# A graph network on one core: layer 1's source rows fetched in eight pieces, with the first piece's comparisons and the reductions of the result placed elsewhere

### What is the reference?

```python
# x, src, dst, edge_attr are inputs; x has passed layer 0 and a layer norm
h = gelu(x @ W_pre + b_pre)
msg = h[src] * edge_attr
aggr = segment_sum(msg, dst)
x1 = x + aggr
y = gelu(gelu(x1 @ W1 + b1) @ W2 + b2)
out = layernorm(x + x1 + y)
```

### What does the change do?

The table goes in eight pieces of 6 or 7 blocks, put behind the window products of the five slots as (0, 1), (2, 3), (4), (5, 6), (7). The comparisons of piece 0 are made on DVE ahead of the group in slot 0 (except in the first round). For this ScalarE turns the source numbers into 16 bits at the end of the round ahead, and they are loaded in slot 0 instead of slot 2. In slot 0 DVE first multiplies the seven gathered tiles, then reduces the first of the five results and multiplies it, and reduces the other four after that.

```diff
-        ERA = NB // PART
+        ERA = 8
+        PIECE = [NB * c // ERA for c in range(ERA + 1)]
...
-        def era(it, u):
-
-            if it is ROUNDS or it is ROUNDS - 1:
-                return range(0)
-            starts = [-(-k * ERA // SLOTS) for k in range(SLOTS + 1)]
-            return range(starts[u], starts[u + 1])
+        def fetching(it):
+
+            return it is not ROUNDS and it is not ROUNDS - 1
+
+        MARKED = ((0, 1), (2, 3), (4,), (5, 6), (7,))
+        FETCHED = MARKED
...
-                    at = ((it + 1) * SLOTS + k) * GE + P * (TILES - 1)
+                    at = ((it + (it is not ROUNDS - 1)) * SLOTS + k) * GE + P * (TILES - 1)
...
-                if u == 2 and len(era(it, u)):
+                if u == 0 and it is not ROUNDS:
                     load_booked_src(it)
...
+            def shorten_src(it):
+
+                act.wait_ge(g_src, 16 * BOOKED * (it + 1))
+                if not first(it):
+                    act.wait_ge(g_hot, it * ERA)
+                act.activation(src16[:, :, 0:ROW3], src_all.rearrange("p (r e) -> p r e", r=3), ACT.Copy)\
+                    .then_inc(g_src16, 1)
...
                 if g is not LAST:
                     feed(g + 1, it + (u + 1) // SLOTS, (u + 1) % SLOTS)
+                if u == SLOTS - 1 and fetching(it):
+                    shorten_src(it + 1)
...
                 if c == 0:
-                    pe.wait_ge(g_out, it + 1)
-                for i in range(PART):
-                    a = c * PART + i
+                    pe.wait_ge(g_out, it * 2 + 1)
+                for i, a in enumerate(range(PIECE[c], PIECE[c + 1])):
...
                 if u == SLOTS - 1:
                     due(pe, it, final)
-                for c in era(it, u):
-                    fetch(it, c)
+                if fetching(it):
+                    for c in FETCHED[u]:
+                        fetch(it, c)
...
-                v.wait_ge(g_done, it * ERA + max(c - HOTS + 1, 0) + 1)
+                if not first(it) or c >= HOTS:
+                    v.wait_ge(g_done, it * ERA + c - HOTS + 2)
...
-            def taken(it):
+            def taken(it, tiles):

                 v.wait_ge(g_done, it * ERA + 1)
-                for t in range(BOOKED):
+                for t in tiles:
                     last = v.tensor_reduce(got[:, t, :], p_got[t].rearrange("p (k d) -> p d k", k=3), AX.X, ALU.add)
                 last.then_inc(g_out, 1)

             def message(g, it, u, ws):
...
+                if u == 0 and fetching(it) and not first(it):
+                    marks(it, 0)
...
-                    if u == 0:
-                        taken(it)
-                    v.wait_ge(g_out, it + 1)
-                    v.tensor_tensor(rows[:, u, cut:TILES * D], got[:, u, :], p_attr[:, cut:TILES * D], ALU.mult)
+                    if u > 0:
+                        v.wait_ge(g_out, it * 2 + 1)
+                        v.tensor_tensor(rows[:, u, cut:TILES * D], got[:, u, :], p_attr[:, cut:TILES * D], ALU.mult)
                 v.wait_ge(e1.rows[u], gathered1(it, u))
-                v.tensor_tensor(rows[:, u, 0:cut], rows[:, u, 0:cut], p_attr[:, 0:cut], ALU.mult).then_inc(e1_msg, 1)
+                product = v.tensor_tensor(rows[:, u, 0:cut], rows[:, u, 0:cut], p_attr[:, 0:cut], ALU.mult)
+                if booked(it, u) and u == 0:
+                    taken(it, range(1))
+                    v.wait_ge(g_out, it * 2)
+                    v.tensor_tensor(rows[:, u, cut:TILES * D], got[:, u, :], p_attr[:, cut:TILES * D], ALU.mult)\
+                        .then_inc(e1_msg, 1)
+                    taken(it, range(1, BOOKED))
+                else:
+                    product.then_inc(e1_msg, 1)
...
-                for c in era(it, u):
-                    (split_and_mark if first(it) else marks)(it, c)
+                if fetching(it):
+                    for c in MARKED[u]:
+                        if first(it):
+                            split_and_mark(it, c)
+                        elif c > 0:
+                            marks(it, c)
```

More of the change, by code:

```diff
@@ L192, in gnn @@
         NB = FULL + 1
-        ERA = NB // PART
+        ERA = 8
+        PIECE = [NB * c // ERA for c in range(ERA + 1)]
         HC = 3 * ROW3
-        assert NB == ERA * PART and HC >= BOOKED * P
+        assert max(b - a for a, b in zip(PIECE, PIECE[1:])) <= PART and ERA % HOTS == 0 and HC >= BOOKED * P
         key_i = sb("key_i", [P, NB], INT32)
@@ L297, in gnn @@
         h_zero = sem("h_zero")
-        h_in = sems("h_in", ERA)
+        h_in = sems("h_in", ERA - 1)
         h_hi = sem("h_hi")
@@ L443, in gathered1, with piece @@
             return 16 * ((TILES - 1) * it + TILES)
-        def era(it, u):
-            if it is ROUNDS or it is ROUNDS - 1:
-                return range(0)
-            starts = [-(-k * ERA // SLOTS) for k in range(SLOTS + 1)]
-            return range(starts[u], starts[u + 1])
+        def fetching(it):
+            return it is not ROUNDS and it is not ROUNDS - 1
+        MARKED = ((0, 1), (2, 3), (4,), (5, 6), (7,))
+        FETCHED = MARKED
+        def piece(c):
+            return slice(PIECE[c], PIECE[c + 1])
         class Steps:
@@ L558, in load_table @@
             def load_table(c):
-                a, b = c * PART, (c + 1) * PART
+                a, b = PIECE[c], PIECE[c + 1]
                 full = min(b, FULL)
+                landed = h_in[min(c, ERA - 2)]
                 sp.dma_start(h32[:, a:full, :], table1[a * P:full * P, :].rearrange("(a p) d -> p a d", p=P))\
-                    .then_inc(h_in[c], 16)
+                    .then_inc(landed, 16)
                 if full < b:
-                    sp.dma_start(h32[0:N - FULL * P, FULL, :], table1[FULL * P:N, :]).then_inc(h_in[c], 16)
+                    sp.dma_start(h32[0:N - FULL * P, FULL, :], table1[FULL * P:N, :]).then_inc(landed, 16)
             plain = load_edges(e1, True)
@@ L776, in feed @@
                 act.activation(p_attr, attr[:, u, :], ACT.Copy).then_inc(e1_fed, 1)
-            def ahead(g, it, u, ws):
[L779 to L784, removed]
-                if first(it):
-                    for c in era(it, u):
-                        piece = slice(c * PART, (c + 1) * PART)
-                        act.wait_ge(h_in[c], 16 if c < ERA - 1 else 32)
-                        act.activation(tab[:, piece, 0, :], h32[:, piece, :], ACT.Copy).then_inc(h_hi, 1)
+            def shorten_src(it):
[4 more added lines that the diff above has]
+                    .then_inc(g_src16, 1)
+            def ahead(g, it, u, ws):
+                if first(it):
+                    if u == 0:
+                        shorten_src(it)
+                    for c in MARKED[u]:
+                        act.wait_ge(h_in[min(c, ERA - 2)], 16 if c < ERA - 2 else 48)
+                        act.activation(tab[:, piece(c), 0, :], h32[:, piece(c), :], ACT.Copy).then_inc(h_hi, 1)
                         act.wait_ge(h_rest, c + 1)
-                        act.activation(tab[:, piece, 1, :], h32[:, piece, :], ACT.Copy).then_inc(h_mid, 1)
+                        act.activation(tab[:, piece(c), 1, :], h32[:, piece(c), :], ACT.Copy).then_inc(h_mid, 1)
                 if g is not LAST:
                     feed(g + 1, it + (u + 1) // SLOTS, (u + 1) % SLOTS)
+                if u == SLOTS - 1 and fetching(it):
+                    shorten_src(it + 1)
             act.sem_inc(e1_msg, 1)
@@ L1265, in split_and_mark @@
             def split_and_mark(it, c):
-                piece = slice(c * PART, (c + 1) * PART)
                 v.wait_ge(h_hi, c + 1)
-                v.tensor_tensor(h32[:, piece, :], h32[:, piece, :], tab[:, piece, 0, :], ALU.subtract).then_inc(h_rest, 1)
+                v.tensor_tensor(h32[:, piece(c), :], h32[:, piece(c), :], tab[:, piece(c), 0, :], ALU.subtract).then_inc(h_rest, 1)
                 marks(it, c)
                 v.wait_ge(h_mid, c + 1)
-                v.tensor_tensor(tab[:, piece, 2, :], h32[:, piece, :], tab[:, piece, 1, :], ALU.subtract).then_inc(h_tab, 1)
-            def taken(it):
+                v.tensor_tensor(tab[:, piece(c), 2, :], h32[:, piece(c), :], tab[:, piece(c), 1, :], ALU.subtract).then_inc(h_tab, 1)
+            def taken(it, tiles):
                 v.wait_ge(g_done, it * ERA + 1)
-                for t in range(BOOKED):
+                for t in tiles:
                     last = v.tensor_reduce(got[:, t, :], p_got[t].rearrange("p (k d) -> p d k", k=3), AX.X, ALU.add)
```

### What did one profiled run look like?

One profiled execution on the slowest core, in us unless ns is written; L12 is line 12 of the kernel. 1 busy time (PEld: TensorE's weight loads), 2 busy tenths in 40 slices (PEclk: granted clock), 3 DMA queues, 4 the chain that ended last, 5 costly groups with the idle time before them and its releaser, 6 DMA issues.

```text
span 5462.3 us, 66528 instructions
## 1 busy us (share of the span) xinstructions
PE 2784.8 (51%) x16652; PEld 2103.2 (39%) x16653; DVE 2435.2 (45%) x6233; ACT 1260.4 (23%) x3759; POOL 2785.7 (51%) x2950
## 2 busy tenths in 40 slices
PE   3322332333333333333347777777776777777776
PEld 2222222222222222222335555555555555555554
DVE  4333333333444444444534544444444555445554
ACT  2222232333333333333410100111101111111111
POOL 4655555556555555555355444444444444444443
PEclk6555555555555555555567787778887788787787
DMA  2111111111111111111132222222222222222221
GB/s 64 34 31 33 31 31 32 33 30 33 31 32 32 32 32 31 32 31 32 31 76 61 60 60 59 60 59 60 61 60 60 59 60 57 59 59 59 56 60 45
DMA packets 350814, 254.00 MB, mean 47 GB/s; under 512 B 253984, under 2 KB 278385, under 8 KB 350554
## 3 DMA queue, kind: packets, MB, share of 16 engines
q0 software_dynamic: 94016, 146.16, 13.1%
q1 hardware_dynamic: 241144, 99.08, 7.9%
q10 hardware_dynamic: 15394, 6.42, 0.5%
HBM read 244.10 MB, written 7.25 MB: 46 GB/s over the span
## 4 chain that ended last, share of the span: by engine, by line
issue 24%; PE 24%; another core or an unknown queue 23%; DVE 18%; ACT 6%; DVEq 4%; ACTq 2%; DMA 0%; POOL 0%; POOLq 0%
PE bank L921 17%; DVE hot L1261 6%; PE bank L907 3%; ACT onehot L675 2%; PE bank L857 2%; DVEq L1077 2%; DVE score L1160 2%; DVE node L1278 1%; DVE score L1144 1%; DVE other L1139 1%; DVE newp L1151 1%; PE bank L853 1%; DVE rows L1295 1%; DVE onehot L1285 1%
## 5 line engine op out<-in xcount | busy, mean ns | idle before, releaser
L623 POOL DMA_INDIRECT rows<-table,src_i x2890 | 2732.5, 945 | 2634.0 <-DMA src_i<-in_src_dram 1730.6
L921 PE MATMUL bank<-node,hot 128*128 128x288 bf16 x9310 | 1528.0, 323 | 498.1 <-issue 441.0
L921 PEld LDWEIGHTS bank<-node,hot 128*128 128x128 bf16 x9310 | 996.9, 110 | 980.9 <-issue 635.5
L857 PE MATMUL bank<-onehot,rows 128*97 128x72 f32 (+1 forms) x3136 | 601.4, 369 | 1222.2 <-ACT onehot L705 997.8
L1261 DVE TENSOR_SCALAR hot<-node,key 128x642 bf16<-128x642 int16 x1862 | 867.4, 540 | 734.7 <-remote 582.9
L857 PEld LDWEIGHTS bank<-onehot,rows 128*97 128x97 f32 x3136 | 545.9, 281 | 1262.7 <-issue 1192.3
L907 PE MATMUL bank<-onehot,rows 128*96 128x72 f32 (+1 forms) x3136 | 396.5, 295 | 241.8 <-DVE acc L1298 187.9
L907 PEld LDWEIGHTS bank<-onehot,rows 128*96 128x96 f32 x3136 | 388.8, 210 | 268.2 <-DVE acc L1298 182.0
L774 ACT ACTIVATE pair<-dst_i 128x8 f32<-128x8 int32 x196 | 35.2, 180 | 1904.3 <-DVE rows L1295 1441.1
L675 ACT ACTIVATE onehot<-iota,far_dst 128x72 f32 (+1 forms) x1568 | 385.2, 328 | 25.0 <-issue 2.2
L1158 DVE TENSOR_TENSOR acc<-acc,bank 97x72 f32 (+1 forms) x196 | 41.9, 214 | 724.0 <-remote 714.2
(11 more groups left out here) (167 smaller groups left out, 2138.7 us busy)
## 6 DMA issues: line engine op xcount, KB each, us to landing
attr<-in_edge_attr_dram SPq DMA_DIRECT2D x190, 336.0 KB
rows<-table,src_i POOLq DMA_INDIRECT x2890
node<-in_src_dram SPq DMA_DIRECT2D x190, 64.0 KB
attr<-in_edge_attr_dram SPq DMA_DIRECT2D x190, 48.0 KB
src_i<-in_src_dram SPq DMA_DIRECT2D x200, 4.0 KB, 2.8
dst_i<-in_dst_dram SPq DMA_DIRECT2D x200, 4.0 KB
src_i<-in_src_dram SPq DMA_DIRECT2D x190, 3.5 KB, 1.6
dst_i<-in_dst_dram SPq DMA_DIRECT2D x190, 3.5 KB
```

The costliest lines, as they stand in the source:

```text
L623: pool.indirect_dma_start(rows[:, u, j * width:(j + 1) * width], None, table, bass.IndirectOffsetOnAxis(ap=src_i[:, u, j:j + 1], axis=0))\
L857: last = pe.matmul(total[:, 0:w], rows0(u)[:, j, 0:D1], wide(weights, w)[:, j, :], start=j == 0, stop=j == TILES - 1)
L921: last = pe.matmul(p_got[t], hot[:, c % HOTS, i, t * P:(t + 1) * P], tab[:, a, :, :].rearrange("p k d -> p (k d)"), start=a == 0, stop=a = ...
```

### How fast was the old version?

| | |
|---|---|
| three runs, median | 5476.51 us (5475.2 to 5482.79) |
| the profiled execution's own time | 5464.11 us |
| its span | 5462.3 us |
| TensorE matmul busy | 2784.8 us (51%) |
| DVE busy | 2435.2 us (45%) |
| GpSimd busy | 2785.7 us (51%) |
| ScalarE busy | 1260.4 us (23%) |
| L921, fetch matmuls, x9310 | 1528.0 us busy, 498.1 us idle before |
| L1261, comparisons, x1862 | 867.4 us busy, 734.7 us idle before |
| L907, window products, x3136 | 396.5 us busy, 241.8 us idle before |

### What did the forecast say?

The prediction took TensorE to set the pace in layer 1, losing time at each round's end. From 5476 us it took 70 (round ends) and 50 (clock) and added 20 (issue waits): 5376 us, range 5290 to 5445.

### What happened to the run time?

Change in run time: +4.3%.

The changed kernel took 5716.44 us (median of 8 runs), the kernel before, beside it, 5479.69 us: ratio 1.0429, interval 1.0409 to 1.0449. In a second set of runs, beside the kernel before on one chip, it was 5694.14 against 5468.43 us, 1.0426 (1.0378 to 1.0474). It is slower by 4.3%.

The account below looks back on a forecast made before the run.

Parts of the forecast that it names:

- 20 us for their growth: Layer 1: fetch waits on issue, 65.4 us in 400, may grow as the queue is driven harder; 20 us taken back.
- nothing is added to TensorE: 245 products a round as before: Layer 1, where TensorE sets the pace: the change leaves its work at 245 products a round, so no cost there.
- At the end of a round 2.4 us are saved: Between last piece and window product: one reduction and one small product remain, about 0.4 + 0.4 us instead of 3.2 us.
- the four reductions that were to hide behind the window product: Slot 0 on DVE: the four later reductions, 1.5 us, fit behind the window product's 1.5 to 2.8 us.
- The 0.98 us ahead of the first fetch part: After slot 0's window product: the fetch's 0.7 us wait for the first comparisons goes, as they are made earlier.
- I count nothing for rounds with a chunk: About 15 of 38 fetching rounds end with a node chunk: no gain counted; the other 23 save 3 us each, 70 us.
- A shorter pause leaves the clock up, 50 us: Behind the round's end: a 1 us pause avoids the half-clock stretch, about 4 us, in a third of the rounds.
- The way to slower that it named: Source numbers loading in slot 0 raise fetch waits on issue over 4 us a round: 5510 us; slower had chance 0.11.

### Why was the prediction wrong?

It said 5376 us (5290 to 5445) and faster with a chance of 0.83; the kernel took 5716 us, slower by 4.3%.

**The main cause** is one that the prediction took for small: TensorE's waits on issue, pauses in its products for which the profile shows no releaser. It added 20 us for their growth. Inside fetch parts and window products they grew from 11.4 to 17 us a round, 208 of the 259 us that 37 rounds of layer 1 got longer. Moving the 49 blocks from 14, 7, 14, 7, 7 in the five slots to 12, 12, 6, 12, 7, with everything else as before, made the kernel slower by 3.1% (2.9 to 3.3), with issue waits of 16.8 us in a round without a chunk and 16.2 us in one with a chunk; putting the old numbers back under the full change brought the loss down to 1.75% and the waits to 13.4 and 14.1 us. (These two ran on a chip on which the kernel before takes 110 us more and has no trace; their ratios are to be compared with 4.3%, their waits with 11.4 us only roughly.) With six of seven gathers left out, the waits vanished in both kernels (0.0 us a round), at about the same 58 GB/s.

The step that failed: "nothing is added to TensorE: 245 products a round as before", read as if the order of the same products among the slots were free. It isn't, since the waits start near three places of TensorE's round and last until about 3.5 us behind the last gather of the run then going. At the third place, by the 262nd of the round's 325 products, a run is going in 11 of 37 rounds before the change and in 33 after. That the new slots themselves bring this about, as they decide when sums come free and with them the gathers, is read from the kernel's order of waits; the run with the slots alone shows the loss, not each link.

"At the end of a round 2.4 us are saved", in rounds without a chunk: the size came true, mostly by another way. The pause behind such a round went from 5.3 to 2.8 us. Only 0.76 us of it is the shorter work on DVE: from the first reduction to the window product it took 3.14 us before and 2.38 us after (means). The window product needs one more thing than the message, DVE's addition of the sum ahead, which the row of the window product before the change names as its releaser (DVE acc L1298). It is this line:

```profile
4069.05 0.22 DVE L1298 TENSOR_TENSOR acc<-acc,bank 96x72 f32 x1
```

After the change this addition stands behind the four reductions that were to hide behind the window product. The other 1.7 us came from the first reduction, which started 2.1 us behind TensorE's last product before and 0.5 us after; that was not forecast, and why it was late before stays open. The 0.98 us ahead of the first fetch part went, as forecast.

"I count nothing for rounds with a chunk": this failed too. These rounds lost most, 10.8 us against 4.5 us in the others. 5.9 us of it are issue waits. The pause behind such a round grew from 4.1 to 6.6 us, since the comparisons of piece 0, 3 us of DVE, now stand between the chunk and the reductions: the first reduction starts 4.2 us behind TensorE's last product, 0.9 us before. The pause ahead of the last part grew from 6.0 to 8.6 us. Moving the shortening of the source numbers (with their load) alone made that pause 7.5 us and the kernel slower by 1.2% (0.7 to 1.7): the shortening stands on ScalarE ahead of the chunk's gelu.

"A shorter pause leaves the clock up, 50 us": not seen. The pause did not come down to the 1 us that this took for granted, and the mean granted clock in the 400 us from 4000 was 0.77, 0.80 before. A long issue wait lets it fall too, as the second of these windows shows, behind one in which TensorE was busy for 1.65 of 4 us (busy us, then granted clock, share of the DMA engines, GB/s):

```profile
4072.00:4076.00 4.00, 1.65 (x13) 1.18 (x10) 2.82 (x6) 0.00 (x0) 3.08 (x4) 0.96 0.62 143
4076.00:4080.00 4.00, 1.06 (x7) 1.35 (x7) 0.00 (x0) 0.00 (x0) 3.09 (x4) 0.50 0.21 43
```

The way to slower that it named, issue waits that grow by more than 4 us a round because the source numbers load in slot 0, had the growth right (5.6 us) and the cause wrong: with the source load back in slot 2 the kernel was still slower by 3.2% and its waits about the same. Its 5510 us was too low as well.

What was right is the plain round without its waits: with six of seven gathers left out, the pause behind a round without a chunk was 2.4 us in the changed kernel and 3.2 us in the one before, and the 0.9 us ahead of the first fetch part were gone. Over all 37 rounds that is worth 1.1 us a round; in the full kernel it is lost in the waits. (One run each, on different chips.)

What stays open: what TensorE waits for during a gather. The Trainium skill, page "Runtime: NRT & Kernel Launch", section "Instruction fetch mechanics", says that an engine takes its instructions in blocks of 256, over a DMA queue of its own, and that a taken branch out of the blocks at hand makes it fetch. A round has 703 records of TensorE, which by an estimate from that figure would be 2.7 such blocks, beside three waiting places near records 160, 405 and 560. But the trace speaks against a fetch at each of them. The page of the kernel before has these on its two instruction queues in the whole run (packets, MB, share of the DMA engines):

```profile
q14 instruction: 233, 1.91, 0.1%
q8 instruction: 27, 0.44, 0.0%
```

From 2920 to 3980 us, some 15 rounds of layer 1, only these queues carried any packet, while TensorE waited on issue as ever:

```profile
q1 hardware_dynamic: 67166, 36.49, 14.2%
q0 software_dynamic: 17472, 26.87, 12.0%
q10 hardware_dynamic: 1200, 0.44, 0.2%
...
PE bank L921 <- issue: 164.2, 227, 2.3
```

No run here moved the three places by themselves.

### What carries over to other kernels?

A row that ends in "issue" is a cost like any other: before moving work among slots, find where in an engine's round these waits fall and what runs beside them. Here it was GpSimd's runs of gathers; a change of placement is to be timed alone. Before hiding work behind an instruction, list all that this instruction waits for: reductions put ahead of the addition it needs were hidden behind nothing. And take a pause apart by the kind of round: as a mean of all rounds the one at the end went only from 4.8 to 4.3 us, which was 2.4 us less behind most rounds and 2.5 us more behind those with a chunk.

### What did the runs show of the hardware?

- Indirect gathers on GpSimd hold up TensorE's issue, though they share no data with it at that point: 11 to 17 us of a round of 67 to 83 us with seven gathers in a group, 0.0 us with one, at about the same total traffic (58 GB/s). With the waits gone the mean granted clock rose to 0.91 (0.77 to 0.80 with them), and a round took 42 to 53 us.
- During these waits the instruction queues of the DMA stood still: no packet on either in 1060 us of the kernel before.
- In such a wait products go one to three at a time, about 0.7 us or a multiple of it apart.
- One kernel differs by 2% between chips: the kernel before took 5589 us on one and 5468 us on another (medians of seven runs each).
